# The opening of an adaptive feed-forward kernel: a smaller weight table, two loads for the MLP's inputs, and another order of first-tile matmuls

## The chip, the cores and the metric

The kernel runs on one core of a Trainium2 chip. The metric is the device time of one execution in microseconds (us), lower is better.

## The reference

For each of 128 samples of 32 channels by 512 values, a small MLP turns the sample's condition vector into attention over 8 kernels. The attention mixes 8 weight matrices and 8 biases into one 32x32 matrix and a bias per sample, which mix the sample's channels. A feed-forward layer with a sparse mixture of 8 low-rank experts of rank 16 follows, and its result is added to the input.

```
h   = gelu(cond @ W0 + b0);  h = gelu(h @ W1 + b1)
att = softmax(h @ W2 + b2)                          # 128 x 8
agg_w = einsum('bk,koi->boi', att, weight)          # 128 x 32 x 32
agg_b = att @ bias_k
y   = einsum('boi,bih->boh', agg_w, x) + agg_b[:, :, None]
base = y @ W_base.T + b_base
wgt  = sparsemax(y @ W_router.T + b_router)         # over 8 experts
h    = einsum('bsd,edr->bser', y, lora_A)
out  = x + base + einsum('bser,bse,ero->bso', h, wgt, lora_B)
```

## The kernel before

The 4,096 rows of x are 32 tiles of 128 rows (four samples each). A tile's channels are mixed by one matmul per 128 columns with a block-diagonal matrix `mixm[:, t]` (`mix(t)`, result in `ps_y`). The mixed tile is split in a high and a low part (ScalarE writes `y_hi`, VectorE `y_lo`), and `project(t)` multiplies the parts with high and low parts of `proj`, which holds base weight, expert matrices and router side by side in four chunks of 128 rows. VectorE routes (`route(t)`), a transposed `g` goes through `lora_out(t)`, and VectorE adds the rest (`finish(t)`).

The order of work is written out by hand for each engine, and semaphores join the engines. Each engine works through its own list in order, and SyncE (SP) issues the loads in the order of its list: `cond_sb` (the condition vectors, W0, b0 and everything else that the MLP needs), `proj_raw` chunk 0, `wk_raw`, chunk 1, `const_sb`, chunks 2 and 3, then x.

Tile 0 is done in another way, since its mixing matrix comes late. `first_tile(c, h)` multiplies the unmixed tile 0 (it stands transposed in `proj_raw`) with half h of chunk c. Eight such calls add up in `ps_out(0)`; ScalarE copies the sum to `v0`, and the mixing is applied to that. A call is one matmul in fp32, which the trace shows as two instructions. The calls wait only for `proj_in[c]` and fill TensorE while the MLP and the attention run on ScalarE and VectorE.

The attention is kept as six blocks of 2 x 8 columns in `att` and is transposed on TensorE to `attT` with 3 x 32 rows. `wk_terms` holds the mixing weights for it, in the same three groups of 32 rows. VectorE makes it from `wk_raw` in two operations (L439, L441), ahead of the reciprocal of the softmax (L444). Nine matmuls of `aggregate`, each over one group of 32 rows and 128 columns, give eight blocks of `ps_agg` and the bias `ps_abias`. With 512 columns per group the blocks 0 to 3 come from group 0, 4 to 7 from group 1, and the bias from group 2, where three blocks of 128 columns are zeros. Blocks 0 to 3 lie in one PSUM bank, 4 to 7 in the next, the bias in a third.

`agg_mm` counts after the last of the nine. Then ScalarE (L356) and VectorE (L464) lay out 8 copies each into `mixm`, and `mix(1)` waits for both:

```
pe.wait_ge(mixm_act, 1)
pe.wait_ge(mixm_dve, 1)
mix(1)
```

Between the aggregation and `mix(1)` TensorE has the rest of `first_tile` and the column sums of proj (L616), which wait for GpSimd's `proj_sum` and, through it, for VectorE's `proj_sum_b` (L457). Twelve matmuls of `keep_busy` at the start and three later ones feed TensorE with constants.

Of the kernel before, what the change touches and what calls it, by code (L numbers as in the profile page):

```python
# [13 lines left out]
P = 128  # L14
CH = 32
# [4 lines left out]
def adaln_ffn_program(nc: bass.Bass, x, cond, wk, proj, b_row, lora_b, consts, out):  # L20
# [3 lines left out]
    B = TOK // CH  # L24
# [4 lines left out]
    K = CH // TERMS  # L29
# [23 lines left out]
    with ctx:  # L53
# [52 lines left out]
        def columns(n, tile):  # L106
            nonlocal at
            at += n
            return tile[:, at - n:at]

        embT, w0, b0, w1, w2, b2, b_router, b1, sign, is_lo = (columns(n, cond_sb) for n in (B, P, 1, P, K, K, E, 1, 1, 1))
        at = 0
        ident, inv_k = (columns(n, const_sb) for n in (P, E))

# [58 lines left out]
        ps_csum_small = ps_o_flat[:, 2 * 512 + BH:3 * 512 + BH].rearrange("p (h n) -> p h n", h=2)[:, :, 0:SMALL]  # L173
        ps_agg = ps_o_all[:, 4:6, :].rearrange("p c (g b) -> p (c g) b", b=B)

        cond_in, wk_in = sem("cond_in"), sem("wk_in")
        b_row_in, const_in, lb_in = sem("b_row_in"), sem("const_in"), sem("lb_in")
        proj_in = [sem(f"proj_in{c}") for c in range(C)]
        x_in = [sem(f"x_in{t}") for t in range(TILES)]
# [1 line left out]
        h0_mm, h0_done, h1_mm, h1_done, lg_mm = (sem(n) for n in ("h0_mm", "h0_done", "h1_mm", "h1_done", "lg_mm"))  # L181
        soft, exp_done, att_done = sem("soft"), sem("exp_done"), sem("att_done")
        att_mm, attT_done, abias_mm, abias_done = (sem(n) for n in ("att_mm", "attT_done", "abias_mm", "abias_done"))
        agg_mm, mixm_zeroed, mixm_act, mixm_dve = (sem(n) for n in ("agg_mm", "mixm_zeroed", "mixm_act", "mixm_dve"))
        agg_act, agg_dve = sem("agg_act"), sem("agg_dve")
        proj_hi_done = [sem(f"proj_hi_done{c}") for c in range(C)]
        csum_mm, wk_split = sem("csum_mm"), sem("wk_split")
# [26 lines left out]
        @block.sync  # L214
        def _(sp):
            def load(t):
                sp.dma_start(xs[:, t, :], x_t[t]).then_inc(x_in[t], 16)

            def store(t):
                sp.wait_ge(out_done, t + 1)  # L220
                sp.dma_start(out_t[t], xs[:, t, :]).then_inc(stored, 16)

            w = proj.shape[1] // C

            def load_proj(c):
                sp.dma_start(proj_raw[:, c, :], proj[:, c * w:(c + 1) * w]).then_inc(proj_in[c], 16)

            sp.dma_start(cond_sb[:, :], cond).then_inc(cond_in, 16)
            load_proj(0)
            sp.dma_start(wk_raw[:, :], wk).then_inc(wk_in, 16)  # L230
            load_proj(1)
            sp.dma_start(const_sb[:, :], consts).then_inc(const_in, 16)
            load_proj(2)
            load_proj(3)
            load(1)
            load(2)
            sp.dma_start(lb_raw[:, :], lora_b).then_inc(lb_in, 16)
            load(0)
            sp.dma_start(b_base[:, :], b_row.broadcast_to([P, D])).then_inc(b_row_in, 16)
            for t in range(3, AHEAD):  # L240
                load(t)
            for t in range(LAST - 1):
                if t + AHEAD < TILES:
                    load(t + AHEAD)
                store(t)
            xs_last = xs[:, LAST:TILES + 1, :].rearrange("p t d -> p (t d)")
            sp.wait_ge(mid_done, 1)
            sp.dma_start(mid(out_t[LAST]), mid(xs_last)).then_inc(stored, 16)
            row = out_t[LAST].rearrange("p (h n) -> p h n", h=2)
            sp.wait_ge(outer_done, 1)  # L250
            sp.dma_start(row[:, 0, 0:QUARTER], outer(xs_last)[:, 0]).then_inc(stored, 16)
            sp.wait_ge(half_done, 1)
            sp.dma_start(out_t[LAST - 1][:, 0:BH], xs[:, LAST - 1, 0:BH]).then_inc(stored, 16)
            sp.wait_ge(stored, 16 * (TILES + 3))

        @block.gpsimd
        def _(pool):
            nc.gpsimd.memset(warm[:, :], 0.0).then_inc(warm_set, 1)
            nc.gpsimd.memset(ones[:, :], 1.0).then_inc(ones_set, 1)
            nc.gpsimd.memset(ones8[:, :], 1.0).then_inc(ones8_set, 1)  # L260
            nc.gpsimd.memset(mixm[:, 0:EARLY, :], 0.0).then_inc(mixm_zeroed, 1)
            nc.gpsimd.memset(mixm[:, EARLY:TILES, :], 0.0).then_inc(mixm_zeroed, 1)

            def residual(t):

                if t == 0:
                    pool.wait_ge(x_in[0], 16)
                else:
                    pool.wait_ge(y_mm, t)
                pool.wait_ge(ab_row_done, t + 1)  # L270
                nc.gpsimd.tensor_tensor(xs[:, t, :], xs[:, t, :], ab_row[:, t % 2, :], ALU.add).then_inc(x_ab_done, 1)  # L271
                pool.wait_ge(b_row_in, 16)
                pool.wait_ge(x_ab_done, t + 1)
                nc.gpsimd.tensor_tensor(xs[:, t, :], xs[:, t, :], b_base[:, :], ALU.add).then_inc(x_sum_done, 1)  # L274

            def lo_proj(c):
                pool.wait_ge(proj_hi_done[c], 1)
                nc.gpsimd.tensor_tensor(proj_lo[:, c, :, :], raw(c), proj_hi[:, c, :, :].bitcast(F32),
                                        ALU.subtract).then_inc(proj_lo_done[c], 1)


            pool.wait_ge(wk_split, 2)
            pool.wait_ge(proj_in[0], 16)
            pool.wait_ge(proj_in[1], 16)
            nc.gpsimd.tensor_tensor(proj_sum[:, :, :], raw(0), raw(1), ALU.add).then_inc(proj_added, 1)
            pool.wait_ge(proj_added, 1)
            pool.wait_ge(proj_added_b, 1)
            for h in range(2):
                nc.gpsimd.tensor_tensor(proj_sum[:, h, :], proj_sum[:, h, :], proj_sum_b[:, h, :],
                                        ALU.add).then_inc(proj_sum_done, 1)  # L290

            def router_bias(tiles, done):

                n = len(range(TILES)[tiles])
                for h in range(2):
                    zh = zb[:, tiles, EH * h:EH * h + EH]
                    nc.gpsimd.tensor_tensor(zh, abias[:, tiles, :].broadcast_to([P, n, EH]),
                                            csum_small[:, h, HH:SMALL].unsqueeze(1).broadcast_to([P, n, EH]),
                                            ALU.mult).then_inc(zb_part, 1)
                pool.wait_ge(zb_part, 2 * done)  # L300
                nc.gpsimd.tensor_tensor(zb[:, tiles, :], zb[:, tiles, :], b_router.unsqueeze(1).broadcast_to([P, n, E]),
                                        ALU.add).then_inc(zb_done, 1)

            lo_proj(1)
            lo_proj(2)
            pool.wait_ge(abias_done, SPT)
            pool.wait_ge(csum_small_done, 1)
            pool.wait_ge(cond_in, 16)
            router_bias(slice(0, EARLY), 1)
            lo_proj(3)  # L310
            residual(0)
            residual(1)
            router_bias(slice(EARLY, TILES), 2)
            for t in range(2, TILES):
                residual(t)

        @block.scalar
        def _(act):
# [33 lines left out]
            def lay_out_mix(tiles, pairs):  # L352
# [4 lines left out]
                                        ps_agg[CH * j:CH * j + CH].rearrange("p g (t s) -> p s t g", s=SPT)[:, s, tiles])  # L357
                return cp

            act.wait_ge(warm_set, 1)  # L360
            nc.scalar.activation(warm[:, :], warm[:, :], ACT.Gelu).then_inc(warmed, 1)
            act.wait_ge(cond_in, 16)
            act.wait_ge(h0_mm, 1)
            nc.scalar.activation(h0[:, :], ps_h0, ACT.Gelu, bias=b0).then_inc(h0_done, 1)
            act.wait_ge(h1_mm, 1)
            nc.scalar.activation(h1[:, :], ps_h1, ACT.Gelu, bias=b1).then_inc(h1_done, 1)
            act.wait_ge(warmed, 1)
# [55 lines left out]
        def _(dve):  # L423
# [6 lines left out]
            nc.vector.tensor_copy(proj_hi[:, 0, :, :], raw(0)).then_inc(proj_hi_done[0], 1)  # L430
            lo_proj(0)
            dve.wait_ge(lg_mm, 1)
            dve.wait_ge(cond_in, 16)
            nc.vector.tensor_tensor(lg[:, :], ps_lg, b2, ALU.add).then_inc(soft, 1)
            dve.wait_ge(soft, 1)
            nc.vector.tensor_reduce(nmx[:, :], lg[:, :], AX_X, ALU.max, negate=True).then_inc(soft, 1)
# [130 lines left out]
        def _(pe):  # L567
# [17 lines left out]
            pe.wait_ge(cond_in, 16)  # L585
            nc.tensor.matmul(ps_h0, w0, embT, start=True, stop=True).then_inc(h0_mm, 1)  # L586
            keep_busy(3)
            pe.wait_ge(h0_done, 1)
            nc.tensor.matmul(ps_h1, w1, h0[:, :], start=True, stop=True).then_inc(h1_mm, 1)  # L589
            first_tile(0, 0)  # L590
# [2 lines left out]
            first_tile(0, 1)  # L593
            first_tile(1, 0)
            first_tile(1, 1)
            pe.wait_ge(att_done, 1)
            pe.wait_ge(const_in, 16)
            nc.tensor.transpose(ps_attT, att[:, :, :, :].bitcast(F32).rearrange("p g n k -> p (g n k)"), ident).then_inc(att_mm, 1)
            first_tile(2, 0)
            def aggregate(n, ps):  # L600
                q, at = slice(n // 4 * CH, n // 4 * CH + CH), n % 4 * P
                return nc.tensor.matmul(ps, wk_terms[q, at:at + P], attT[q, :], start=True, stop=True)  # L602

            pe.wait_ge(attT_done, 1)
            pe.wait_ge(wk_split, 2)
            aggregate(NG, ps_abias).then_inc(abias_mm, 1)
            for n in range(NG):
                mm = aggregate(n, ps_agg[:, n, :])
            mm.then_inc(agg_mm, 1)
            first_tile(2, 1)  # L610
            for h in range(2):
                first_tile(3, h)
            pe.wait_ge(ones_set, 1)
            for h in range(2):
                pe.wait_ge(proj_sum_done, h + 1)
# [161 lines left out]
```

## Time and profile before

| | |
|---|---|
| Time, median of 3 runs (lowest, highest) | 180.72 us (180.27, 180.83) |
| Time of the profiled execution | 180.53 us |
| Its span | 178.6 us |
| TensorE matmul busy | 174.6 us (98%) |
| VectorE, ScalarE, GpSimd busy | 109.9, 84.1, 96.9 us |
| Granted TensorE clock | 1.00 of full speed |
| Load of `cond_sb`, `wk_raw` | 206 KB, 192 KB |

The span is the profiled part of that execution; 1.93 us of its time lie around it. All instants below are us from the start of the span. PE is TensorE's matmul row and PEld its weight loads, DVE is VectorE, ACT ScalarE, POOL GpSimd. Matmuls overlap, so that a group's busy time is longer than the time by which it moves on; the start of the next row tells that.

### The profile page before, as it was taken

To read this page: it belongs to the slowest core of one execution; us is meant where nothing else is said; L and a number is where in the kernel's file an instruction comes from. 1 tells how busy PE (TensorE), PEld (TensorE's weight loads), DVE (VectorE), ACT (ScalarE), POOL (GpSimd) and SP (SyncE) were. 2 spreads that over 40 slices of the span, in tenths; PEclk is the share of its full clock that TensorE was granted. 3 is DMA by queue.
4 is the path that set the end of the run, shared out by engine and by line. 5 is a ranking of instruction groups with operands and counts; after the bars stand their busy time and mean duration, and the time that the engine had idled before them with its cause. 6 is when DMAs were issued, how large, how long until landed. Compare 5 with 4: busy or idle time off the path is not lost.

```text
span 178.6 us, 3421 instructions
## 1 busy us (share of the span) xinstructions
PE 174.6 (98%) x1244; PEld 169.8 (95%) x1244; DVE 109.9 (62%) x387; ACT 84.1 (47%) x181; POOL 96.9 (54%) x85
## 2 busy tenths in 40 slices
PE   8999999999999999999999999999999999999993
PEld 5569999999999999999999999999999999999992
DVE  0785997675666555566655555665555566655583
ACT  4778366666454335534533454454345535433410
POOL 8279995435555444455544445555444455546460
PEclk9999999999999999999999999999999999999999
DMA  5992023344334224443433344343234534220205
GB/s 188 343 354 106 4 82 113 86 138 132 117 133 124 85 83 127 132 126 125 124 89 100 101 136 132 117 132 111 94 80 135 133 118 134 73 77 10 108 4 176
DMA packets 18704, 21.36 MB, mean 120 GB/s; under 512 B 8992, under 2 KB 9888, under 8 KB 18688
## 3 DMA queue, kind: packets, MB, share of 16 engines
q1 hardware_dynamic: 10624, 19.16, 32.7%
q10 hardware_dynamic: 8064, 1.99, 5.3%
q8 instruction: 10, 0.16, 0.5%
q14 instruction: 6, 0.05, 0.1%
HBM read 10.98 MB, written 8.39 MB: 108 GB/s over the span
## 4 chain that ended last, share of the span: by engine, by line
PE 96%; DVE 2%; DVEq 0%; issue 0%
PE ps_o L635 60%; PE ps_y L620 15%; PE ps_o L646 12%; PE ps_o L702 2%; PE ps_o L579 2%; PE ps_o L573 2%; PE ps_o L660 1%; PE ps_o L616 1%; PE ps_o L708 0%; DVE wk_terms L441 0%; PE ps_y L589 0%; DVE xs L560 0%; PE ps_o L641 0%; PE ps_y L586 0%; DVE wk_signed L439 0%; PE ps_o L602 0%
## 5 line engine op out<-in xcount | busy, mean ns | idle before, releaser
L271 POOL TENSOR_TENSOR xs<-xs,ab_row 128x512 f32<-128x512 f32 x32 | 41.5, 1296 | 66.1 <-ACT ab_row L330 66.0
L635 PE MATMUL ps_o<-proj_hi,y_hi 128*128 128x324 f32 x240 | 57.7, 322 | 0.0
L635 PE MATMUL ps_o<-proj_hi,y_lo 128*128 128x324 f32 x240 | 55.3, 311 | 0.0
L635 PE MATMUL ps_o<-proj_lo,y_hi 128*128 128x324 f32 x240 | 55.1, 311 | 0.0
L520 DVE TENSOR_TENSOR xs<-ps_o,xs 128x512 f32<-128x512 f32 x30 | 20.7, 691 | 46.1 <-PE ps_o L646 46.0
L274 POOL TENSOR_TENSOR xs<-xs,b_base 128x512 f32<-128x512 f32 x32 | 41.7, 1304 | 4.6
L635 PEld LDWEIGHTS ps_o<-proj_hi,y_lo 128*128 128x128 f32 x240 | 40.5, 188 | 0.0
L635 PEld LDWEIGHTS ps_o<-proj_lo,y_hi 128*128 128x128 f32 x240 | 40.3, 188 | 0.0
L330 ACT ACTIVATE ab_row<-csum,abias 128x512 f32<-128x512 f32 x32 | 23.2, 726 | 34.4 <-issue 34.3
L635 PEld LDWEIGHTS ps_o<-proj_hi,y_hi 128*128 128x128 f32 x240 | 38.4, 189 | 0.0
L321 ACT CAST y_hi<-ps_y 128x512 fp32r<-128x512 f32 x31 | 18.2, 587 | 42.1 <-PE ps_y L620 42.1
L620 PE MATMUL ps_y<-mixm,xs 128*128 128x128 f32 x248 | 32.6, 274 | 0.0
L620 PEld LDWEIGHTS ps_y<-mixm,xs 128*128 128x128 f32 x248 | 31.3, 191 | 0.3 <-issue 0.2
L480 DVE TENSOR_TENSOR y_lo<-ps_y,y_hi 128x512 fp32r<-128x512 f32 x31 | 21.4, 691 | 0.8 <-ACT y_hi L321 0.8
L646 PE MATMUL ps_o<-lb_hi,gT_lo 128*128 128x256 f32 x62 | 17.4, 280 | 0.0
L646 PE MATMUL ps_o<-lb_hi,gT_hi 128*128 128x256 f32 x62 | 17.3, 279 | 0.0
L646 PE MATMUL ps_o<-lb_lo,gT_hi 128*128 128x256 f32 x62 | 17.3, 279 | 0.0
L348 ACT COPY gT<-gT_parts 128x256 uint16<-128x256 uint16 x27 | 13.2, 490 | 0.0
L646 PEld LDWEIGHTS ps_o<-lb_hi,gT_hi 128*128 128x128 f32 x62 | 11.6, 188 | 0.0
L646 PEld LDWEIGHTS ps_o<-lb_hi,gT_lo 128*128 128x128 f32 x62 | 11.6, 188 | 0.0
L646 PEld LDWEIGHTS ps_o<-lb_lo,gT_hi 128*128 128x128 f32 x62 | 11.6, 188 | 0.0
L341 ACT COPY g_parts<-g 128x256 uint16<-128x256 uint16 x27 | 10.8, 401 | 1.1 <-DVE g L513 1.1
(99 smaller groups left out, 159.3 us busy)
## 6 DMA issues: line engine op xcount, KB each, us to landing
xs<-x_in_dram SPq DMA_DIRECT2D x32, 256.0 KB, 3.0
out_dram<-xs SPq DMA_DIRECT2D x30, 256.0 KB, 2.0
proj_raw<-proj_dram SPq DMA_DIRECT2D x4, 388.0 KB, 5.1
gT_parts<-g_parts ACTq DMA_TRANSPOSE x27, 2.3
lb_raw<-lora_b_dram SPq DMA_DIRECT2D x1, 256.0 KB, 6.5
b_base<-b_row_dram SPq DMA_DIRECT2D x1, 256.0 KB, 7.0
cond_sb<-cond_dram SPq DMA_DIRECT2D x1, 206.0 KB, 2.4
wk_raw<-wk_dram SPq DMA_DIRECT2D x1, 192.0 KB, 4.4
```

The lines of the kernel that those rows point to most:

```text
L271: nc.gpsimd.tensor_tensor(xs[:, t, :], xs[:, t, :], ab_row[:, t % 2, :], ALU.add).then_inc(x_ab_done, 1)
L274: nc.gpsimd.tensor_tensor(xs[:, t, :], xs[:, t, :], b_base[:, :], ALU.add).then_inc(x_sum_done, 1)
L321: nc.scalar.copy(y_hi[:, t % 2, :, :], ps_y(t % 2)).then_inc(y_hi_done, 1)
L330: nc.scalar.activation(ab_row[:, t % 2, :].rearrange("p (h n) -> p h n", h=2), csum_base, ACT.Copy, scale=abias[:, t, :]).then_inc(ab_row_ ...
L341: nc.scalar.copy(g_parts[:, p, :, :], g[:, p, :].bitcast(U16).rearrange("p (n h) -> p h n", h=2)).then_inc(parted, 1)
L348: nc.scalar.copy(gT[:, p, :].bitcast(U16).rearrange("p (n h) -> p h n", h=2), gT_parts[:, p, :, :]).then_inc(joined, 1)
L480: nc.vector.tensor_tensor(y_lo[:, t % 2, :, :], ps_y(t % 2), y_hi[:, t % 2, :, :].bitcast(F32), ALU.subtract).then_inc(y_lo_done, 1)
L520: nc.vector.tensor_tensor(xs[:, t, :].rearrange("p (h n) -> p h n", h=2), ps_base(t), xs[:, t, :].rearrange("p (h n) -> p h n", h=2), ALU. ...
L573: nc.tensor.matmul(ps_warm, one.broadcast_to([P, P]), one.broadcast_to([P, 2 * P]), start=True, stop=True)
L620: return nc.tensor.matmul(ps[:, c, :], xs[:, t, c * P:(c + 1) * P], mixm[:, t, :], start=True, stop=True)
L635: mm = nc.tensor.matmul(ps_half(t, h), a[:, t % 2, c, :], b[:, c, h, :], start=(m < 2), stop=(m >= 6 * C - 2), skip_group_check=True)
L646: mm = nc.tensor.matmul(ps_base(t)[:, h], a[:, t % 2, :], b[:, h * BH:(h + 1) * BH], start=False, stop=(n == 2), skip_group_check=True)
```

## The change

- SP loads the first 257 columns of `cond` (condition vectors, W0, b0). The other 155 columns are a load that ScalarE issues ahead of its first activation, with a semaphore `mlp_in` of its own. The second MLP matmul, its activation and two later users wait for it.
- The three zero blocks of `wk` are gone: each group of 32 rows now has three blocks of 128 columns (384 in place of 512), nine in all. Group 2 gives blocks 3 and 7 and the bias.
- `first_tile(2, 0)` stands ahead of the transposition of the attention.
- The three matmuls of group 2 come first. Then `first_tile(3, 0)`, a wait for the first two of these three, and the six matmuls of groups 0 and 1.

```diff
-            sp.dma_start(cond_sb[:, :], cond).then_inc(cond_in, 16)
+            sp.dma_start(cond_sb[:, 0:FIRST], cond[:, 0:FIRST]).then_inc(cond_in, 16)
...
+            act.dma_start(cond_sb[:, FIRST:], cond[:, FIRST:]).then_inc(mlp_in, 16)
             act.wait_ge(warm_set, 1)
...
+            act.wait_ge(mlp_in, 16)
             act.wait_ge(h1_mm, 1)
...
+            pe.wait_ge(mlp_in, 16)
             pe.wait_ge(h0_done, 1)
...
             first_tile(1, 1)
+            first_tile(2, 0)
             pe.wait_ge(att_done, 1)
...
-            first_tile(2, 0)
-            def aggregate(n, ps):
-                q, at = slice(n // 4 * CH, n // 4 * CH + CH), n % 4 * P
+            first_tile(2, 1)
+
+            def aggregate(place, ps):
+                q, at = slice(place // 3 * CH, place // 3 * CH + CH), place % 3 * P
...
             pe.wait_ge(attT_done, 1)
             pe.wait_ge(wk_split, 2)
-            aggregate(NG, ps_abias).then_inc(abias_mm, 1)
-            for n in range(NG):
-                mm = aggregate(n, ps_agg[:, n, :])
+
+            aggregate(7, ps_agg[:, 3, :])
+            aggregate(8, ps_agg[:, 7, :]).then_inc(agg_third_mm, 1)
+            aggregate(6, ps_abias).then_inc(abias_mm, 1)
+            first_tile(3, 0)
+            pe.wait_ge(agg_third_mm, 1)
+            for place, n in enumerate((0, 1, 2, 4, 5, 6)):
+                mm = aggregate(place, ps_agg[:, n, :])
             mm.then_inc(agg_mm, 1)
-            first_tile(2, 1)
-            for h in range(2):
-                first_tile(3, h)
+            first_tile(3, 1)
...
-    wk = np.concatenate([wk, np.zeros((K, 3 * 128), wk.dtype)], axis=1)
+    wk = wk.reshape(K, 9, 128)[:, [0, 1, 2, 4, 5, 6, 8, 3, 7]]
```

TensorE's list before, from the third MLP matmul (`ps_y<-cond_sb,h`) to `mix(1)`. A row with `proj_raw` is `first_tile`, one with `att` the transposition, one with `wk_terms` the aggregation, one with `proj_sum` the column sums:

```order
L592 MATMUL ps_y<-cond_sb,h 128x8
L579 MATMUL ps_o<-proj_raw 128x324 x3
L598 MATMUL ps_y<-const_sb,att 96x128
L579 MATMUL ps_o<-proj_raw 128x324
L602 MATMUL ps_y<-attT,wk_terms 128x128
L602 MATMUL ps_o<-attT,wk_terms 128x128 x8
L579 MATMUL ps_o<-proj_raw 128x324 x3
L616 MATMUL ps_o<-proj_sum,ones 128x324 x2
L620 MATMUL ps_y<-mixm,xs 128x128 x4
```

TensorE's list of the changed kernel for the same stretch:

```order
L597 MATMUL ps_y<-cond_sb,h 128x8
L583 MATMUL ps_o<-proj_raw 128x324 x4
L604 MATMUL ps_y<-const_sb,att 96x128
L583 MATMUL ps_o<-proj_raw 128x324
L609 MATMUL ps_o<-attT,wk_terms 128x128 x2
L609 MATMUL ps_y<-attT,wk_terms 128x128
L583 MATMUL ps_o<-proj_raw 128x324
L609 MATMUL ps_o<-attT,wk_terms 128x128 x6
L583 MATMUL ps_o<-proj_raw 128x324
L626 MATMUL ps_o<-proj_sum,ones 128x324 x2
L630 MATMUL ps_y<-mixm,xs 128x128 x4
```

Four first-tile matmuls in place of three stand ahead of the transposition, and one now stands between the third and the fourth of the nine aggregation matmuls. The total of each kind is as before.

ScalarE's list of the changed kernel begins with the second load, and its second activation has the new wait:

```order
L318 UNCONDITIONAL_BRANCH [waits barrier_Pool_Activation_PE_DVE_SP_release]
L362 DMA cond_sb<-cond_dram 128x155
L364 ACT_TABLE_LOAD
L364 ACTIVATE warm<-warm 128x1 [waits warm_set]
L367 ACTIVATE h<-ps_y,cond_sb 128x128 [waits h0_mm,cond_in]
L370 ACTIVATE h<-ps_y,cond_sb 128x128 [waits h1_mm,mlp_in]
```

The table load of the first activation moved behind the issue of that load.

## Rows read from the trace of the kernel before

**Rows 1.** The page: busy time of each engine, and the chain's shares

```profile
PE 174.6 (98%) x1244; PEld 169.8 (95%) x1244; DVE 109.9 (62%) x387; ACT 84.1 (47%) x181; POOL 96.9 (54%) x85
...
PE 96%; DVE 2%; DVEq 0%; issue 0%
```

**Rows 2.** The chain that ended last, in order of time: start, length, what

```profile
8.67 0.31 PE ps_y L598
...
10.13 1.83 PE ps_o L579 x6
...
13.06 0.89 PE ps_y L620 x8
```

**Rows 3.** Busy time by stretch: PE, PEld, DVE, ACT, POOL, clock, DMA share, GB/s

```profile
6.20:8.30 2.10, 2.10 (x9) 0.97 (x7) 1.85 (x7) 1.86 (x5) 0.28 (x1) 1.00 0.98 350
8.30:8.70 0.40, 0.05 (x2) 0.03 (x2) 0.28 (x2) 0.23 (x1) 0.40 (x1) 1.00 1.04 395
8.70:12.50 3.80, 3.80 (x21) 2.54 (x22) 3.14 (x10) 2.70 (x10) 2.87 (x4) 1.00 1.04 346
...
16.00:176.00 160.00, 159.70 (x1173) 159.40 (x1171) 101.31 (x362) 73.35 (x157) 86.00 (x69) 1.00 0.34 103
```

**Rows 4.** Timeline up to the transposed attention: start, busy, what [idle before]

```profile
0.74 2.27 PEld L573 LDWEIGHTS ps_o<-const-bfloat16-1.0 128*128 128x128 bf16 x12 [0.74 <-issue]
...
3.13 0.50 PEld L586 LDWEIGHTS ps_y<-cond_sb 128*128 128x128 f32 x2
...
4.45 0.50 PEld L589 LDWEIGHTS ps_y<-h,cond_sb 128*128 128x128 f32 x2 [0.36 <-ACT h L364]
...
6.68 0.47 DVE L439 TENSOR_SCALAR wk_signed<-wk_raw,cond_sb 96x512 fp32r<-96x512 f32 x1
...
6.96 0.84 PEld L579 LDWEIGHTS ps_o<-proj_raw 128*128 128x128 f32 x4 [0.47 <-DMA proj_raw<-proj_dram]
...
7.19 0.75 DVE L441 SCALAR_TENSOR_TENSOR wk_terms<-wk_raw,cond_sb,wk_signed 96x512 fp32r<-96x512 f32 x1
...
8.46 0.73 ACT L325 CAST proj_hi<-proj_raw 128x648 fp32r<-128x648 f32 x1 [0.39 <-DMA proj_raw<-proj_dram]
...
8.67 0.31 PE L598 MATMUL ps_y<-const_sb,att 128*96 128x128 f32 x1 [0.35 <-DVE att L451]
...
8.82 0.71 PE L579 MATMUL ps_o<-proj_raw 128*128 128x324 f32 x2
...
9.02 0.29 DVE L454 CAST attT<-ps_y 96x128 fp32r<-96x128 f32 x1 [0.41 <-PE ps_y L598]
```

**Rows 5.** The same timeline from the aggregation to `mix(1)` (L620)

```profile
9.46 0.67 PE L602 MATMUL ps_o<-attT,wk_terms 32*128 32x128 f32 x8
9.52 0.83 DVE L457 TENSOR_TENSOR proj_sum_b<-proj_raw 128x648 f32<-128x648 f32 x1 [0.21 <-DMA proj_raw<-proj_dram]
...
10.06 1.90 PE L579 MATMUL ps_o<-proj_raw 128*128 128x324 f32 x6
10.19 2.17 ACT L356 COPY mixm<-ps_o 32x64 f32<-32x64 f32 x8 [1.00 <-PE ps_o L602]
10.39 2.26 DVE L464 COPY mixm<-ps_o 32x64 f32<-32x64 f32 x8
...
11.80 1.25 PE L616 MATMUL ps_o<-proj_sum,ones 128*128 128x324 f32 x4
...
12.24 0.30 PEld L616 LDWEIGHTS ps_o<-proj_sum,ones 128*128 128x128 f32 x2 [0.25 <-POOL proj_sum L289]
...
12.72 1.04 PEld L620 LDWEIGHTS ps_y<-mixm,xs 128*128 128x128 f32 x8 [0.18 <-issue]
```

**Rows 6.** The same timeline, from `y_hi` of tile 1 to `project(1)`

```profile
13.98 0.58 ACT L321 CAST y_hi<-ps_y 128x512 fp32r<-128x512 f32 x1 [0.21 <-PE ps_y L620]
...
15.66 0.30 PEld L635 LDWEIGHTS ps_o<-proj_hi,y_hi 128*128 128x128 f32 x2
```

**Rows 7.** DMA issues: KB, us from issue to landing

```profile
cond_sb<-cond_dram SPq DMA_DIRECT2D x1, 206.0 KB, 2.4
```

More of the change, by code:

```diff
@@ L111, in adaln_ffn_program @@
         embT, w0, b0, w1, w2, b2, b_router, b1, sign, is_lo = (columns(n, cond_sb) for n in (B, P, 1, P, K, K, E, 1, 1, 1))
+        FIRST = B + P + 1
         at = 0
@@ L174, in adaln_ffn_program @@
         ps_agg = ps_o_all[:, 4:6, :].rearrange("p c (g b) -> p (c g) b", b=B)
-        cond_in, wk_in = sem("cond_in"), sem("wk_in")
+        cond_in, mlp_in, wk_in = sem("cond_in"), sem("mlp_in"), sem("wk_in")
         b_row_in, const_in, lb_in = sem("b_row_in"), sem("const_in"), sem("lb_in")
@@ L183, in adaln_ffn_program @@
         att_mm, attT_done, abias_mm, abias_done = (sem(n) for n in ("att_mm", "attT_done", "abias_mm", "abias_done"))
-        agg_mm, mixm_zeroed, mixm_act, mixm_dve = (sem(n) for n in ("agg_mm", "mixm_zeroed", "mixm_act", "mixm_dve"))
+        agg_mm, agg_third_mm, mixm_zeroed, mixm_act, mixm_dve = (sem(n) for n in ("agg_mm", "agg_third_mm", "mixm_zeroed", "mixm_act", "mixm_dve"))
         agg_act, agg_dve = sem("agg_act"), sem("agg_dve")
@@ L307, in _ @@
             pool.wait_ge(csum_small_done, 1)
-            pool.wait_ge(cond_in, 16)
+            pool.wait_ge(mlp_in, 16)
             router_bias(slice(0, EARLY), 1)
@@ L432, in _ @@
             dve.wait_ge(lg_mm, 1)
-            dve.wait_ge(cond_in, 16)
+            dve.wait_ge(mlp_in, 16)
             nc.vector.tensor_tensor(lg[:, :], ps_lg, b2, ALU.add).then_inc(soft, 1)
```

## The prediction

> **What bounds the kernel now.** I read the page first: matmuls are busy 98% of the span, and the chain that ended last is 96% TensorE [rows 1]. Then I read the stretches, to see where TensorE is not full. From 16 to 176 us it is busy 159.70 of 160 us at the full granted clock [rows 3]. So whatever shifts the moment at which this dense part begins shifts the end by the same amount, and nothing there can take the shift back. All that the change touches lies ahead of it.
>
> In the opening, two things meet at `mix(1)`. On TensorE itself the chain runs through the transposition, the aggregation, six instructions of `first_tile` and the column sums, and the copies into `mixm` aren't on it [rows 2]. But the timeline shows the copies just beneath it. VectorE's eight begin at 10.39 and take 2.26, so they end at 12.65, and the first weight load of `mix(1)` is at 12.72, after 0.18 us in which no weight was loaded [rows 5]. ScalarE's eight end at 12.36. The column sums' last weight load ended at 12.54, within 0.2 us of the copies. So `mix(1)` has two limits of nearly equal lateness, TensorE's own queue and the copies. To gain, both must come earlier; to lose, one is enough.
>
> The copies start on `agg_mm`: the last aggregation matmul ends at 9.46 + 0.67 = 10.13, and ScalarE starts at 10.19. VectorE starts 0.20 later only because `proj_sum_b` holds it until 10.35 [rows 5]. TensorE's one real hole in matmul work is the 0.35 us ahead of the transposition at 8.67, where it waits for the attention [rows 4]; of the stretch from 8.30 to 8.70 it is busy 0.05 [rows 3].
>
> **The change part by part.** *First load smaller.* The first MLP matmul loads weights at 3.13, when the twelve constant loads have ended at 3.01 [rows 4]. `cond_sb` landed 2.4 us after its issue at 0.74, about 3.14 [rows 7]. Landing earlier can bring that matmul forward by 0.1 at most, and the steps below show that nothing late depends on it: 0. The Trainium skill, DMA: Bandwidth & Descriptors, Anatomy of one DMA, fits a fixed 2.0 us plus bytes at 436 GB/s. As an estimate by it, 206 KB take 2.5 us, where the trace has 2.4, and the first part's 129 KB 2.3, a gain of 0.2 that the constant matmuls would cover by half. Its section on issuing engines says that loads issued by several engines share the same 16 DMA engines, so no bandwidth is gained.
>
> *Second load.* ScalarE issues 77 KB at about 0.74. The second MLP matmul needs it at 4.45 [rows 4], 1.3 us after the whole `cond_sb` had landed before. The table load behind it moves by one issue (under half a us), which ScalarE's wait for the first matmul hides. Cost 0.
>
> *Smaller table.* VectorE's two operations go from 512 to 384 columns. They take 0.47 and 0.75 [rows 4]. A quarter off both is 0.30; a good part of each is a fixed cost, so I take 0.20 (bounds 0.05 and 0.30). The attention, ready just ahead of 8.67, is then ready at about 8.43. The table's load is 48 KB less, at 350 GB/s [rows 3] 0.14 us less DMA time ahead of chunks 1 to 3 of proj (bounds 0 and 0.2). The waits on chunk 1 that ended at 6.96 and on chunk 2 at 8.46 then end at 6.82 and 8.32 [rows 4].
>
> *`first_tile(2, 0)` ahead of the transposition.* It can't start before chunk 2 is there, at 8.32 at the weight load and 0.15 later at the matmul (as 8.67 and 8.82 [rows 4]), so at 8.47. Its two instructions move TensorE on by 0.29 each: six from 10.06 to the next group's start at 11.80 [rows 5]. The transposition starts at 8.47 + 0.56 to 0.58, about 9.04, in place of 8.67: **+0.37**. The attention, ready at 8.43, waits for TensorE now. `attT` moves from 9.02 to 9.39, the first aggregation matmul from 9.46 to 9.83; `first_tile(2, 1)` covers that wait as `first_tile(2, 0)` did.
>
> *The aggregation.* The nine matmuls take 0.67 in all before, and the same nine are left [rows 5]. Between third and fourth stand now the two instructions of `first_tile(3, 0)`: **+0.57**. Chunk 3, for which `proj_sum_b` waited until 9.52 [rows 5], is there. The wait on the third group's results needs one matmul to drain, and the 0.57 us cover it: 0. Without that cover it would be the duration of a matmul, about 0.3. The last aggregation matmul ends at 10.13 + 0.37 + 0.57 = 11.07.
>
> *The copies.* Both engines start at 11.13. For ScalarE that is 0.94 later, for VectorE 0.74, since `proj_sum_b` now runs from 9.71 to 10.54 and no longer delays it. VectorE ends at 11.13 + 2.26 = 13.39, ScalarE at 13.30. The weight load of `mix(1)` moves from 12.72 to 13.46: **+0.74**.
>
> *TensorE's queue meanwhile.* `first_tile(3, 1)` starts near 10.9 and moves on to about 11.6. The second half of the column sums waits for GpSimd, which begins 0.19 later than before with `proj_sum_b`, so at 12.43 rather than 12.24 [rows 5]. TensorE is through its loads at 12.75 and sits idle for some 0.7 us. The hole of 0.35 is filled, and a larger one opens ahead of `mix(1)`.
>
> *Behind it.* `y_hi` starts at 13.98 [rows 6] when `mix(1)` has ended. ScalarE is behind by 0.94 there but had 0.21 us idle, so it is ready at 14.71, and `mix(1)` has ended at 14.72. `project(1)`, at 15.66 [rows 6], follows `mix(2)` on TensorE and shifts with it. GpSimd is only 0.2 late, so nothing there gets worse.
>
> **Sum.** 0 + 0 + 0.74 on an execution of 180.53 gives 181.27. The median shown is 0.19 above that execution, so for the median I write **181.4** (between 181.27 and 181.46). Bounds of the mechanism: if chunk 2 comes early enough not to be waited for, TensorE goes on from its last chunk-1 matmul and the transposition starts near 8.6, the last aggregation matmul ends near 10.65 and the shift is +0.3. If the loads aren't earlier at all, 0.14 is added: +0.88.
>
> **The rivals.**
> - *The loads come early, chunk 2 isn't waited for.* For it: the table is smaller and the MLP's part no longer stands in SP's queue. Against: the DMA engines are full, at a share of 0.98 to 1.04 from 6.2 us on [rows 3], so only bytes saved count. It gives +0.3, 181.0, which is no measurable change.
> - *The aggregation becomes slower by itself.* Three matmuls of one group of rows now come first, and six run on two groups that must not meet the third in a bank. The nine took 0.67 in all, 0.07 each, though one alone has a duration near 0.3. If three can't overlap, they cost 3 x 0.27 = 0.8 in place of 0.2, +0.6 on top of the +0.74, since the copies wait for the last of them: 182.0. Against: four of one group stood in a row before without that. The Trainium skill, TensorEngine Tiling (Array Packing), Gotcha 1, says that different row tiles can't use one PSUM bank at the same time; that is the wait that the change adds. TensorE: Matmul & The Clock Gate, Part 3, says that a weight load overlaps running matmuls only in another row group; the 0.07 per matmul in this trace do not show such a cost.
> - *The second load is late.* The matmul at 4.45 and all behind it shift. With the attention ready at 8.43 and the transposition at 9.04 there is 0.6 us of cover, so it decides only from a landing after about 5.0. Then a landing at 5.4 gives 181.8.
> - *The other side: faster.* TensorE's queue decides, not the copies, as the chain says [rows 2]. The hole of 0.35 is closed, the attention comes 0.2 earlier, and `mix(1)` moves forward with both: 180.72 - 0.55 = 180.2. It needs the last aggregation matmul by about 9.85, while the matmuls placed ahead of it add 1.15 us of work. Against it also stands that copies need 2.26 us after that matmul.
> - *Nothing:* the terms cancel within what can be measured, 180.7.
>
> **How the numbers follow.** Copies late as worked out: 0.50. Loads early, 181.0: 0.17. Aggregation slower, 182.0: 0.12. Second load late: 0.05. Faster: 0.10. Nothing: 0.06. A change of 0.3%, 0.54 us, is about what can be told from none here; that is 181.26 and up, or 180.18 and down. The likeliest case has its own range, 181.0 to 181.6, of which about a fifth lies below 181.26. So slower is 0.39 + 0.12 + 0.05 = 0.56, same 0.11 + 0.17 + 0.06 = 0.34, faster 0.10. The range 180.7 to 182.0 leaves out the faster case and some of the late loads.
>
> **What would show it.** In the trace of the changed kernel: the transposition at about 9.0 with a first-tile matmul, not the attention, ahead of it; ScalarE's copies starting at 11.1; an idle TensorE of some 0.7 us ahead of `mix(1)`, whose weight load is at 13.5; project(1) at 16.4. The prediction is wrong if the transposition starts at or ahead of 8.7, or if `mix(1)` starts near 12.7 though the aggregation ended after 10.6, or if the dense part changes its length.

## The result: slower by 0.5%

| | before | changed |
|---|---|---|
| Median, 11 runs each | 180.72 us | 181.60 us |
| Lowest to highest | 180.27 to 180.84 | 181.11 to 182.19 |
| Profiled execution, its span | 180.53, 178.6 us | 181.84, 180.0 us |

The ratio is 1.0051 (95% interval 1.0039 to 1.0062), some 0.9 us. Ratios are of fast executions alone, which leaves out two single ones further on, of 444 us in loads_table and of 982 us in only_inside.

The page of the changed kernel, busy time and the chain's shares, answers to [rows 1]:

```profile
PE 175.1 (97%) x1244; PEld 169.4 (94%) x1244; DVE 108.7 (60%) x387; ACT 84.1 (47%) x181; POOL 96.5 (54%) x85
...
PE 93%; DMA 3%; ACT 1%; SPq 1%; DVE 0%; issue 0%; DVEq 0%
```

The matmuls are the same work. Two things are new on the chain. DMA and SPq (SyncE issuing loads) are there because this execution's chain starts with the wait for chunk 1, which ends at 7.15; one of the later profiles of the kernel before, before_third, has the same 3% and 1%, so the change doesn't explain them. ScalarE is new in all three profiles of the changed kernel, and at one place. The chain in order of time shows it (start, length, what), against [rows 2]:

```profile
9.12 0.11 PE ps_y L604
...
10.25 0.74 PE ps_o L583 x2
10.99 0.51 PE ps_o L609 x6
11.50 0.02 issue
11.53 0.27 ACT mixm L357
...
13.46 0.27 ACT mixm L357
13.72 0.19 issue
13.91 1.13 PE ps_y L630 x8
```

Before, the chain stayed on TensorE from the aggregation to `mix(1)`. Now it leaves TensorE at 11.50 and goes through ScalarE's eight copies, of which the first and the last are shown. The timeline of the changed kernel gives the steps (start, busy, what, [idle before]); line numbers are some 4 to 10 higher than before, so L583 is `first_tile`, L604 the transposition, L609 the aggregation, L626 the column sums, L630 `mix`, L645 `project`:

```profile
3.36 0.50 PEld L590 LDWEIGHTS ps_y<-cond_sb 128*128 128x128 f32 x2 [0.34 <-DMA cond_sb<-cond_dram]
...
6.45 0.41 DVE L443 TENSOR_SCALAR wk_signed<-wk_raw,cond_sb 96x384 fp32r<-96x384 f32 x1
6.89 0.61 DVE L445 SCALAR_TENSOR_TENSOR wk_terms<-wk_raw,cond_sb,wk_signed 96x384 fp32r<-96x384 f32 x1
...
7.15 0.84 PEld L583 LDWEIGHTS ps_o<-proj_raw 128*128 128x128 f32 x4 [0.89 <-DMA proj_raw<-proj_dram]
...
8.30 0.30 PEld L583 LDWEIGHTS ps_o<-proj_raw 128*128 128x128 f32 x2 [0.30 <-DMA proj_raw<-proj_dram]
...
8.95 0.27 PE L604 MATMUL ps_y<-const_sb,att 128*96 128x128 f32 x1
...
9.47 0.82 DVE L461 TENSOR_TENSOR proj_sum_b<-proj_raw 128x648 f32<-128x648 f32 x1
9.70 0.29 PEld L609 LDWEIGHTS ps_o<-attT,wk_terms 32*128 32x128 f32 x2 [0.45 <-DVE attT L458]
...
9.92 0.19 PEld L609 LDWEIGHTS ps_y<-attT,wk_terms 32*128 32x128 f32 x1
9.98 0.27 PE L609 MATMUL ps_y<-attT,wk_terms 32*128 32x128 f32 x1
10.18 0.30 PEld L583 LDWEIGHTS ps_o<-proj_raw 128*128 128x128 f32 x2
10.18 0.81 PE L583 MATMUL ps_o<-proj_raw 128*128 128x324 f32 x2
...
10.92 0.41 PEld L609 LDWEIGHTS ps_o<-attT,wk_terms 32*128 32x128 f32 x6 [0.45 <-issue]
10.92 0.56 PE L609 MATMUL ps_o<-attT,wk_terms 32*128 32x128 f32 x6
...
11.53 2.28 DVE L468 COPY mixm<-ps_o 32x64 f32<-32x64 f32 x8 [1.24 <-PE ps_o L609]
...
13.91 1.13 PE L630 MATMUL ps_y<-mixm,xs 128*128 128x128 f32 x8 [0.61 <-ACT mixm L357]
...
16.75 0.30 PEld L645 LDWEIGHTS ps_o<-proj_hi,y_hi 128*128 128x128 f32 x2
```

The transposition is 0.28 later than in [rows 4]. The aggregation, from its first matmul at 9.70 to the last result at 10.92 + 0.56 = 11.48, takes 1.78 us in place of the 0.67 of [rows 5]. The copies start at 11.53 on both engines, 1.34 later on ScalarE and 1.14 on VectorE. The weight load of `mix(1)` is at 13.88 in place of 12.72, and `project(1)` at 16.75 in place of 15.66 [rows 6].

Behind that no length changes. The last `lora_out` matmul ahead of the end phase stands in the two timelines, before and changed, at

```profile
175.42 0.28 PE L646 MATMUL ps_o<-lb_hi,gT_lo 128*128 128x256 f32 x1
```

```profile
176.55 0.28 PE L656 MATMUL ps_o<-lb_hi,gT_lo 128*128 128x256 f32 x1
```

That is 162.70 us behind the weight load of `mix(1)` before and 162.67 us in the changed kernel.

### The profile page after: what moved, and what is told of

Read it like the earlier page. It is cut to its first block, busy times and chain, and to the rows that moved or that the text cites. A ratio compares the mean times of both kernels' runs of the same rounds, so it can differ in the third digit from the quotient of the medians.

```text
span 180.0 us, 3424 instructions
## 1 busy us (share of the span) xinstructions
PE 175.1 (97%) x1244; PEld 169.4 (94%) x1244; DVE 108.7 (60%) x387; ACT 84.1 (47%) x181; POOL 96.5 (54%) x85
## 4 chain that ended last, share of the span: by engine, by line
PE 93%; DMA 3%; ACT 1%; SPq 1%; DVE 0%; issue 0%; DVEq 0%
PE ps_o L645 59%; PE ps_y L630 15%; PE ps_o L656 12%; DMA proj_raw<-proj_dram 3%; PE ps_o L712 2%; PE ps_o L583 2%; ACT mixm L357 1%; PE ps_o L670 1%; PE ps_o L609 0%; PE ps_o L718 0%; DVE xs L564 0%; PE ps_o L651 0%; SPq L231 0%; SPq L227 0%; SPq L229 0%
## 5 line engine op out<-in xcount | busy, mean ns | idle before, releaser
L272 POOL TENSOR_TENSOR xs<-xs,ab_row 128x512 f32<-128x512 f32 x32 | 41.0, 1281 | 67.8 <-ACT ab_row L331 67.8
L645 PE MATMUL ps_o<-proj_hi,y_hi 128*128 128x324 f32 x240 | 57.7, 322 | 0.0
L645 PE MATMUL ps_o<-proj_hi,y_lo 128*128 128x324 f32 x240 | 55.3, 311 | 0.0
L645 PE MATMUL ps_o<-proj_lo,y_hi 128*128 128x324 f32 x240 | 55.1, 311 | 0.0
L645 PEld LDWEIGHTS ps_o<-proj_hi,y_lo 128*128 128x128 f32 x240 | 40.5, 188 | 0.0
L645 PEld LDWEIGHTS ps_o<-proj_lo,y_hi 128*128 128x128 f32 x240 | 40.3, 188 | 0.0
L645 PEld LDWEIGHTS ps_o<-proj_hi,y_hi 128*128 128x128 f32 x240 | 38.4, 189 | 0.0
L630 PE MATMUL ps_y<-mixm,xs 128*128 128x128 f32 x248 | 32.7, 275 | 0.6 <-ACT mixm L357 0.6
L630 PEld LDWEIGHTS ps_y<-mixm,xs 128*128 128x128 f32 x248 | 31.2, 191 | 1.3 <-ACT mixm L357 1.1
```

What stands on the lines that cost most here:

```text
L630: return nc.tensor.matmul(ps[:, c, :], xs[:, t, c * P:(c + 1) * P], mixm[:, t, :], start=True, stop=True)
L645: mm = nc.tensor.matmul(ps_half(t, h), a[:, t % 2, c, :], b[:, c, h, :], start=(m < 2), stop=(m >= 6 * C - 2), skip_group_check=True)
```

## The experiments

Eight edited kernels and four repeated profiles. "Aggregation" is always from the start of its first matmul to the last result. Ratios are to the kernel before; 0.1% is 0.18 us.

| kernel | aggregation, us | weight load of mix(1) | ratio (interval) |
|---|---|---|---|
| before | 0.67 | 12.72 | |
| changed | 1.78 | 13.88 | 1.0051 (1.0039 to 1.0062) |
| loads_table | 1.05 | 12.59 | 1.0002 (0.9992 to 1.0012) |
| only_ahead | 1.05 | 13.30 | 1.0012 (0.9998 to 1.0026) |
| only_inside | 1.78 | 13.83 | 1.0024 (1.0011 to 1.0036) |
| inside_old_table | 1.77 | 13.78 | 1.0039 (1.0023 to 1.0055) |
| constant_inside | 1.25 | 13.08 | 1.0017 (1.0008 to 1.0027) |
| two_inside | 2.77 | 14.88 | 1.0079 (1.0063 to 1.0096) |
| ahead_of_all_nine | 0.67 | 13.20 | 1.0003 (0.9991 to 1.0016) |
| wait_inside | 1.16 | 13.06 | 1.0033 (1.0012 to 1.0054) |

### loads_table: both half chunks back

```diff
             first_tile(1, 1)
-            first_tile(2, 0)
             pe.wait_ge(att_done, 1)
...
-            first_tile(2, 1)
+            first_tile(2, 0)
...
-            first_tile(3, 0)
             pe.wait_ge(agg_third_mm, 1)
...
-            first_tile(3, 1)
+            first_tile(2, 1)
+            for h in range(2):
+                first_tile(3, h)
```

> The changed kernel with both half chunks back where they stood: first_tile(2, 0) behind the transposition, first_tile(3, 0) behind the aggregation. The split load, the smaller table, the new order of the nine aggregation matmuls and the wait on the third group stay, the wait now without cover. Theory A (the two moved half chunks delay the aggregation, and the copies with it): the transposition starts near 8.4, the aggregation takes about 1.05 us in place of 0.67 because the wait is open, the copies start near 10.3, the weight load of mix(1) is near 12.65, and the time is that of before within 0.2 us. Theory B (loads and table are to blame: chunk 1 landed 0.15 us later than before, cond_sb 0.2 later): the kernel stays 0.5 us or more above the one before.

Ratio 1.0002. Theory B falls: split load, smaller table and new order together cost nothing that can be measured, and gain nothing. The timeline of this kernel:

```profile
8.26 0.32 PE L603 MATMUL ps_y<-const_sb,att 128*96 128x128 f32 x1
...
9.05 0.43 PE L608 MATMUL ps_o<-attT,wk_terms 32*128 32x128 f32 x2
...
9.54 0.56 PE L608 MATMUL ps_o<-attT,wk_terms 32*128 32x128 f32 x6
```

The transposition is 0.41 earlier than in [rows 4], but the aggregation ends at 10.10, where it ended at 10.13: in this execution its new form costs the 0.38 that the earlier attention gives. That the smaller table brought the attention forward isn't shown by it: two later profiles of the kernel before have the transposition at 8.27 and 8.18 with the old table.

### only_inside and only_ahead: one half chunk moved at a time

The changed kernel with `first_tile(2, 0)` alone back behind the transposition:

```diff
             first_tile(1, 1)
-            first_tile(2, 0)
             pe.wait_ge(att_done, 1)
...
-            first_tile(2, 1)
+            first_tile(2, 0)
...
             mm.then_inc(agg_mm, 1)
+            first_tile(2, 1)
             first_tile(3, 1)
```

> The changed kernel with first_tile(2, 0) back behind the transposition; first_tile(3, 0) still inside the aggregation. Theory A: transposition near 8.4, aggregation from first weight load to last result 1.78 us as in the changed kernel, copies from about 11.0, mix(1) near 13.3, time +0.6 us over before. Theory B: as the changed kernel, +0.9. If the half chunk inside costs only its own 0.57 us, +0.3.

The changed kernel with `first_tile(3, 0)` alone back behind the aggregation:

```diff
-            first_tile(3, 0)
             pe.wait_ge(agg_third_mm, 1)
...
-            first_tile(3, 1)
+            for h in range(2):
+                first_tile(3, h)
```

> The changed kernel with first_tile(3, 0) back behind the aggregation; first_tile(2, 0) still ahead of the transposition. Theory A: transposition at 8.95 as in the changed kernel, aggregation about 1.05 us with the open wait, copies from about 10.8, mix(1) near 13.1, time +0.4 us over before. Theory B: as the changed kernel, +0.9.

Aggregation 1.78 and 1.05, as theory A said; `mix(1)` at 13.83 and 13.30, later than its 13.3 and 13.1. On the time the half chunk inside costs 1.0024, 0.43 us, and the one ahead 1.0012, 0.22 us, whose interval still touches 1. Each is less than expected (0.6 and 0.4). Their sum of 0.65 us is 0.3 short of what both together cost, which is within the intervals. Read from the changed kernel's side, 1.0051, taking back the one ahead gives 0.27% (0.49 us) and taking back the one inside 0.39% (0.70 us). In only_inside the transposition was not early, against the expectation: chunk 0 landed at 5.5 there, and the attention came late (8.87). So both moves seem to be part of the loss, the one inside the aggregation the larger; by itself, against the kernel before, only that one is told from no change.

### inside_old_table: the half chunk inside, nothing else

```diff
             for n in range(NG):
                 mm = aggregate(n, ps_agg[:, n, :])
+                if n == 1:
+                    first_tile(3, 0)
             mm.then_inc(agg_mm, 1)
             first_tile(2, 1)
-            for h in range(2):
-                first_tile(3, h)
+            first_tile(3, 1)
```

> The kernel before with one edit: first_tile(3, 0) stands between the third and the fourth of the nine aggregation matmuls. Table, loads and banks are the old ones, and there is no wait inside the aggregation. Theory C (changing between a 32-row group and the whole array costs TensorE time by itself, wait or no wait): the aggregation takes about 1.6 us, mix(1) is near 13.5, +0.75 us. Theory D (the extra time inside came from the wait on the third group): the aggregation takes 0.67 + 0.57 = 1.24 us, mix(1) is near 13.1, +0.4 us.

Theory C, with more than its 1.6 us: with the old table, the old banks and no wait, the aggregation takes 1.77 us. `mix(1)` is at 13.78 (13.5 expected), and 1.0039 is 0.70 us (0.75 expected). The same 0.45 us without a weight load stand ahead of the second part. Timeline of inside_old_table:

```profile
9.62 0.18 PEld L602 LDWEIGHTS ps_y<-attT,wk_terms 32*128 32x128 f32 x1 [0.45 <-DVE attT L454]
9.62 0.32 PE L602 MATMUL ps_y<-attT,wk_terms 32*128 32x128 f32 x1
9.63 0.29 PEld L602 LDWEIGHTS ps_o<-attT,wk_terms 32*128 32x128 f32 x2
9.63 0.43 PE L602 MATMUL ps_o<-attT,wk_terms 32*128 32x128 f32 x2
...
9.99 0.81 PE L579 MATMUL ps_o<-proj_raw 128*128 128x324 f32 x2
10.73 0.52 PEld L602 LDWEIGHTS ps_o<-attT,wk_terms 32*128 32x128 f32 x6 [0.45 <-issue]
10.73 0.66 PE L602 MATMUL ps_o<-attT,wk_terms 32*128 32x128 f32 x6
```

So neither the table nor the wait on the third group makes the changed kernel's aggregation long; this half chunk in its middle adds 1.10 us, of which 0.57 are its own. The 1.78 there and the 1.77 here hide two differences of 0.1 that cancel: the changed kernel's three matmuls ahead of the half chunk, all of one group, take 0.55 (9.70 to 10.25) and these three, of two groups, 0.44 (9.62 to 10.06), and the six behind it 0.56 and 0.66. What makes them is told under ahead_of_all_nine.

### constant_inside and two_inside: the size of an interruption

```diff
             for n in range(NG):
                 mm = aggregate(n, ps_agg[:, n, :])
+                if n == 1:
+                    keep_busy(1)
```

> The kernel before with one constant bf16 matmul over the whole array (128 x 256) between the third and the fourth aggregation matmul. Its own work is some 0.1 to 0.2 us. Theory C (leaving and re-entering the 32-row groups costs by itself): the aggregation takes about 1.2 to 1.3 us in place of 0.67, and mix(1) moves by about 0.4 us, +0.4 us on the time. Theory D (only the work that is put in counts): aggregation 0.8 us, time within 0.1 us of before.

```diff
             for n in range(NG):
                 mm = aggregate(n, ps_agg[:, n, :])
+                if n == 1:
+                    first_tile(2, 1)
+                if n == 4:
+                    first_tile(3, 0)
             mm.then_inc(agg_mm, 1)
-            first_tile(2, 1)
-            for h in range(2):
-                first_tile(3, h)
+            first_tile(3, 1)
```

> The kernel before with two half chunks inside the aggregation, first_tile(2, 1) after the third and first_tile(3, 0) after the sixth matmul. Theory C: each costs what one cost in the run inside_old_table, 1.1 us, so the aggregation takes 2.9 us in place of 0.67; less the 0.2 us that VectorE's proj_sum_b covers, mix(1) is near 14.8 and the time is +1.9 to +2.0 us. Theory D: 0.67 + 2 x 0.57 = 1.8 us, mix(1) near 13.7, +0.9 us.

A single small matmul over the whole array makes the aggregation 0.58 longer, though it moves TensorE on by only 0.21 itself. The time, 1.0017 or 0.31 us, is near theory C's 0.4. Timeline of constant_inside:

```profile
9.34 0.43 PE L602 MATMUL ps_o<-attT,wk_terms 32*128 32x128 f32 x2
...
9.71 0.28 PE L573 MATMUL ps_o<-const-bfloat16-1.0 128*128 128x256 bf16 x1
9.92 0.52 PEld L602 LDWEIGHTS ps_o<-attT,wk_terms 32*128 32x128 f32 x6
9.93 0.66 PE L602 MATMUL ps_o<-attT,wk_terms 32*128 32x128 f32 x6
```

Two half chunks make it 2.10 longer, 1.05 each. Timeline of two_inside:

```profile
10.11 0.81 PE L579 MATMUL ps_o<-proj_raw 128*128 128x324 f32 x2
10.85 0.29 PEld L602 LDWEIGHTS ps_o<-attT,wk_terms 32*128 32x128 f32 x3 [0.45 <-issue]
...
11.22 0.81 PE L579 MATMUL ps_o<-proj_raw 128*128 128x324 f32 x2
11.96 0.40 PEld L602 LDWEIGHTS ps_o<-attT,wk_terms 32*128 32x128 f32 x3 [0.45 <-issue]
```

From one half chunk to the three aggregation matmuls behind it takes 0.74 where half chunks in a row take 0.57, and the three take 0.37 where three of nine in a row take 0.2. So an interruption costs some 0.35 to 0.5 us besides its work. `mix(1)` is at 14.88 as theory C had it; the time, +1.43 us, is less than its 1.9 to 2.0.

### ahead_of_all_nine: the same work, not inside

```diff
             first_tile(2, 0)
+            first_tile(2, 1)
...
             mm.then_inc(agg_mm, 1)
-            first_tile(2, 1)
             for h in range(2):
```

> The kernel before with first_tile(2, 1) moved from behind the aggregation to directly ahead of it; the nine matmuls stay together. The same half chunk's work stands ahead of the copies as in inside_old_table, but the groups are entered once. Theory C: the aggregation starts 0.57 later and still takes 0.67, less the 0.2 us of cover, mix(1) is near 13.1, +0.35 us. If the half chunk costs 1.1 us wherever it stands, +0.9 us.

The aggregation is 0.67 again. The same amount of matmul work stands ahead of the copies as in inside_old_table, yet the ratio is 1.0003, not 1.0039. The expected +0.35 us is missing too: `mix(1)` is 0.48 late in the profile, but the median isn't. Timeline of ahead_of_all_nine:

```profile
8.80 0.32 PE L598 MATMUL ps_y<-const_sb,att 128*96 128x128 f32 x1 [0.66 <-DVE att L451]
...
10.14 0.18 PEld L603 LDWEIGHTS ps_y<-attT,wk_terms 32*128 32x128 f32 x1 [0.45 <-issue]
```

VectorE had written `attT` by 9.44 here, and still no weight is loaded in the 0.45 us ahead of the groups of 32 rows.

What the engine waits for is seen when the starts are set against the ends. Here the whole-array matmuls ahead end at 10.21 (by the profile, which models the ends), and the first weight load behind them is at 10.14, 0.07 ahead of that. It is so at every change of kind in all fourteen profiles, in both directions: in constant_inside the three group matmuls end at 9.34 + 0.43 = 9.77 and the constant starts at 9.71, the constant ends at 9.99 and the next weights are loaded at 9.92.

Between matmuls over the whole array it is not so, not even where the number format and the PSUM tile change. In the kernel before, the six `first_tile` instructions end at 10.06 + 1.90 = 11.96 [rows 5] and the column sums' first weight load stands 0.43 ahead of that; the first MLP matmul (fp32) ends at 3.29 + 0.64 = 3.93 and the bf16 constants' first weight load stands 0.42 ahead of it:

```profile
3.29 0.64 PE L586 MATMUL ps_y<-cond_sb 128*128 128x128 f32 x2
3.51 0.58 PEld L573 LDWEIGHTS ps_o<-const-bfloat16-1.0 128*128 128x128 bf16 x3
...
11.53 0.46 PEld L616 LDWEIGHTS ps_o<-proj_sum,ones 128*128 128x128 f32 x2
```

So between groups of 32 rows and the whole array nearly all of the overlap of a weight load with the matmul ahead of it is lost.

The length of an uninterrupted run of group matmuls follows from its fullest group. One alone has a duration of 0.32 us. Weight loads of different groups start together: in inside_old_table that of the bias (group 2) is at 9.62 and the first of group 0 at 9.63. Within one group they start 0.11 us apart: in the changed kernel the three of group 2 are at 9.70, 9.81 and 9.92, and in the kernel before, whose fullest groups have four, the last is at 9.79, 0.33 behind the first. With 0.07 overlapped at each change of kind, the lengths of the aggregation are then sums. inside_old_table is 0.44 + 0.81 + 0.66 - 2 x 0.07 = 1.77, the changed kernel 0.55 + 0.81 + 0.56 - 2 x 0.07 = 1.78, and two_inside 0.44 + 0.81 + 0.44 + 0.81 + 0.55 - 4 x 0.07 = 2.77, each as measured. An interruption costs more than its own work because the half chunk counts with its whole 0.81 in place of the 0.57 by which it moves a full queue on, and because each new run starts again with 0.32.

### wait_inside: the wait alone

```diff
+            aggregate(0, ps_agg[:, 0, :])
+            aggregate(1, ps_agg[:, 1, :])
             aggregate(NG, ps_abias).then_inc(abias_mm, 1)
-            for n in range(NG):
+            pe.wait_ge(abias_mm, 1)
+            for n in range(2, NG):
                 mm = aggregate(n, ps_agg[:, n, :])
```

> The kernel before with blocks 0 and 1 ahead of the bias, and then a wait for the bias matmul's result ahead of the other six; nothing stands between. It prices the wait alone. In loads_table the aggregation took 1.05 us with such a wait and the new table. If the wait is what costs there: about 1.05 us here too, less 0.2 us of cover, +0.2 us on the time. If it is the new grouping: 0.7 us, no change.

Aggregation 1.16: an open wait of TensorE for its own result costs 0.49 here. With the new table the whole was 1.05, so the wait can account for all of the new form's 0.38. The time is 1.0033, 0.60 us (interval 0.2 to 1.0), where 0.2 was expected. loads_table has such a wait too, and 1.0002; the runs don't show whether its smaller table makes up for it. In the changed kernel `first_tile(3, 0)` covers it, but at 1.78 - 1.05 = 0.73 more than it would have cost open.

### Four profiles more

> The kernel before, unchanged, profiled again. In the eight edited kernels mix(1) moved by 0.3 to 0.5 us more in the profile than the median time did. If that is because the first profile of before was an execution with early loads, mix(1) stands later here, near 13.0 to 13.1, and the chunks of proj land at other instants than 4.86, 6.93, 8.43. If mix(1) is at 12.7 again within 0.1, part of a late mix(1) is given back later in the kernel.

> The kernel before, unchanged, a third profile, for the spread: as in before_again, mix(1) between 12.7 and 13.2 according to when the loads land; the time follows mix(1) one for one.

> The changed kernel, unchanged, profiled again. The aggregation takes 1.78 us again whatever the loads do. The transposition follows chunk 2 by 0.65 us, so mix(1) stands between 13.6 and 14.1 with the landing of chunk 2.

> The changed kernel, unchanged, a third profile: as after_again, the aggregation 1.78 us, mix(1) between 13.6 and 14.1.

| | chunk 0 | aggregation | mix(1) | last lora matmul | time |
|---|---|---|---|---|---|
| before | 4.89 | 0.67 | 12.72 | 175.42 | 180.53 |
| before_again | 4.45 | 0.67 | 12.26 | 175.03 | 180.14 |
| before_third | 4.52 | 0.67 | 12.44 | 175.12 | 180.14 |
| changed | 4.55 | 1.78 | 13.88 | 176.55 | 181.84 |
| after_again | 5.09 | 1.78 | 13.56 | 176.22 | 181.30 |
| after_third | 4.71 | 1.78 | 13.79 | 176.43 | 181.48 |

The aggregation's length is the same each time; where it stands moves from execution to execution. The loads of one and the same program land 0.4 to 0.5 us apart (chunk 0). From `mix(1)` to the last `lora_out` matmul all six have 162.64 to 162.77 us, so nothing is given back behind `mix(1)`, and each execution's time is `mix(1)` plus 167.69 to 167.96. The expectation that before's first profile had early loads was wrong the other way round: both new ones were earlier still. In after_again, whose `mix(1)` is just ahead of the 13.6 to 14.1 expected, the transposition at 8.62 waits for the attention and not for chunk 2.

That leaves one thing open. By the mean of three profiles `mix(1)` moved by 1.27 us (12.47 to 13.74), by the medians the time moved by 0.88. All three profiled executions of before lie under its median of 180.72, so the profiles seem to show it at its earlier end; the runs don't show why. With the 167.7 to 168.0 us between `mix(1)` and the time, a median execution of before (180.72) has its `mix(1)` at 12.8 to 13.0 and one of the changed kernel (181.60) at 13.6 to 13.9, by estimate; what holds before's `mix(1)` back there isn't in any trace.

## Why the prediction was right, and the term that was off

- **What bounds it.** Right. The dense part kept its length, and the time followed `mix(1)`.
- **First load smaller: 0.** The time agrees; the step doesn't. The first MLP matmul came 0.23 later, at 3.36, with a wait for `cond_sb` that landed 2.6 us after its issue, not 2.3. Two of three profiles of before show 3.31 and 3.35 with the whole load, so this is the loads' spread. The Trainium skill's fit of 2.0 us plus bytes (DMA: Bandwidth & Descriptors, Anatomy of one DMA), made on loads that GpSimd issues while these are SyncE's, gave the smaller part 0.2 less than the whole. Three profiles each show 2.4, 2.5 and 2.6 us for the whole and 2.4, 2.5 and 2.6 for the part.
- **Second load: 0.** Right: it landed 2.8 us after its issue at 0.74, so at 3.54, and the matmul that needs it starts at 4.74.
- **Smaller table.** VectorE's operations take 0.41 and 0.61, together 0.20 less, as taken. The wait for chunk 2 ended at 8.30 (8.32 forecast); that for chunk 1 at 7.15 (6.82). Chunk 1's wait ends between 6.44 and 7.51 in the kernels with the old table, so the 0.14 us credited to fewer bytes can't be seen, and that chunk 2 fits is as much luck.
- **`first_tile(2, 0)` ahead.** Mechanism right, +0.28 in place of +0.37: the transposition is at 8.95, 0.65 behind the first weight load on chunk 2, as it is in after_third (8.88). In after_again it is at 8.62, where the attention decides. That is a start ahead of 8.7, which the prediction had named as a sign of being wrong, so this term holds in two executions of three. Alone it costs 0.22 us of time, with an interval that includes no change (only_ahead).
- **The aggregation, +0.57.** This term was mis-sized: it measures +1.11. The half chunk was priced at its own work. What was left out is that TensorE all but empties between work on the whole array and work on groups of 32 rows, at some 0.35 to 0.5 us an interruption with the matmuls' own start and end. The step's other half, that the wait is covered, fits the traces: 1.78 with the wait and the new table, 1.77 without either. Its price uncovered, taken as 0.3, measures 0.38 (loads_table) and 0.49 (wait_inside). The rival in which the aggregation gets slower by itself had the place and nearly the size (+0.6; it measures +0.54), but its cause, three matmuls of one group that can't overlap, makes only the first run 0.11 longer (0.55 against 0.44), and the six behind are as much shorter. The prediction set aside the rule on weight loads of one row group because it saw 0.07 per matmul; that is the mean over three groups that load side by side, and within a group the loads are 0.11 apart.
- **A faint hint was in the trace of before.** `attT` was written by 9.02 + 0.29 = 9.31 [rows 4], but the aggregation starts at 9.46, and the `first_tile` matmuls ahead of it end at 8.82 + 0.71 = 9.53. A following `first_tile` would start 0.15 us ahead of that end (its spacing is 0.29, its duration 0.44). The group matmuls start 0.08 behind that instant, and the first weight load of either kind stands 0.07 ahead of the end of the other kind (9.46 and 9.53, 10.06 and 10.13). The 0.07 per matmul that the prediction used holds for nine in a row, 9.46 to 10.06. The Trainium skill, TensorEngine Tiling (Array Packing), Key Properties, says that changing the tiling mode "drains the TensorE". The runs agree: at each change the next weights are loaded only 0.06 to 0.08 us ahead of the end of the last matmul, which leaves 0.45 us without a weight load behind a `first_tile` instruction and 0.11 behind the constant (9.81 to 9.92).
- **The copies, +0.74.** Mechanism right, with 0.20 absorbed by `proj_sum_b`: VectorE starts 1.14 late and ScalarE 1.34. The size follows from the aggregation: `mix(1)` at 13.88, not 13.46, and `project(1)` at 16.75, not 16.4.
- **The hole.** 0.35 us closed and 0.61 opened ahead of `mix(1)` (0.7 forecast), and 0.37 at chunk 1.
- **Rivals.** Faster failed on the spot that it needed: the last aggregation result came at 11.48, not by 9.85. The case of early loads needed the transposition near 8.6; after_again had it at 8.62, and `mix(1)` was at 13.56 all the same, since the aggregation takes 1.78 there too.

The forecast of 181.4 is 0.2 under the measured 181.6. In the traces `mix(1)` moved by 1.16, not 0.74, while the medians moved by 0.88. So the nearness of the number is in part luck: a term that was 0.54 too small stands against the difference that is left open above.

## What to carry to other kernels

Filling a hole on the busiest engine is no gain by itself; ask what waits behind the work that is put there. Here 0.35 us of idle TensorE were filled, and eight copies of 0.27 us each, which the change leaves as long as they were, started 1.1 to 1.3 us later. Where two limits are within 0.2 us of each other, as TensorE's queue and the copies were, the one that is not on the chain has to be priced as if it were. Keep matmuls on groups of 32 rows together; price something placed between them by the change of mode, not by its own duration.

## What the runs showed of the hardware

- Nine matmuls on three groups of 32 rows take 0.67 us in a row. Weight loads of different groups start together, those of one group 0.11 us apart. A single bf16 matmul over the whole array among them, with 0.21 us of its own, makes that 1.25; half a chunk in fp32 makes it 1.77, two make it 2.77.
- Between groups of 32 rows and the whole array, in either direction, the first weight load starts 0.06 to 0.08 us ahead of the end of the last matmul of the other kind. Between matmuls over the whole array it starts some 0.4 us ahead of it (11.53 against 11.96, 3.51 against 3.93).
- A wait of TensorE for its own result, with nothing between, made 0.67 us into 1.16.
- The same load in the same program landed at 4.45, 4.52 and 4.89 us in three executions. `mix(1)` stood at 12.26, 12.44 and 12.72 in them, a spread of 0.46 us.
